# Attention and experts on eight cores: the first stretch regrouped, with split idle products on TensorE

**Profile.** How to read it: one execution, slowest core, us unless ns; L and a number is a source line. 1 busy time by engine, 2 the same in 40 slices (tenths; PEclk the granted TensorE clock), 3 DMA queues, 4 the chain that set the end, 5 groups by cost and what they waited for, 6 DMA issues and landing times.

```text
span 285.4 us, 5087 instructions; the slowest of 8 cores (284.1 to 285.4 us)
## 1 busy us (share of the span) xinstructions
PE 267.3 (94%) x1427; PEld 226.5 (79%) x1427; DVE 208.5 (73%) x384; ACT 178.0 (62%) x226; POOL 86.5 (30%) x113
## 2 busy tenths in 40 slices
PE   1497999989999999999999999999999999998986
PEld 1285789978878888888888888888888899996766
DVE  4587865686878668868888888889888544566871
ACT  2676665555665675576556766666666677754661
POOL 5268576760000000000000699999500000000210
PEclk9999999999999999999999999999999999999999
DMA  5950000000000000000039100000000000000000
GB/s 154 240 105 3 0 0 2 0 4 0 0 2 1 0 2 1 0 2 0 0 92 288 65 0 3 0 0 3 1 0 2 1 0 2 0 3 0 0 5 20
DMA packets 3875, 7.16 MB, mean 25 GB/s; under 512 B 620, under 2 KB 2440, under 8 KB 3464
## 3 DMA queue, kind: packets, MB, share of 16 engines
q1 hardware_dynamic: 3848, 6.84, 8.7%
HBM read 6.69 MB, written 0.13 MB: 24 GB/s over the span
## 4 chain that ended last, share of the span: by engine, by line
PE 87%; DMA 3%; DVE 3%; issue 3%; ACT 2%; SPq 1%; DVEq 0%; ACTq 0%
PE psum L1179 11%; PE psum L1314 10%; PE psum L1313 10%; PE psum L1315 10%; PE psum L1345 10%; PE psum L1346 10%; PE psum L1355 10%; DMA wk<-wk_dram 3%; PE psum L1108 3%; PE psum L1253 2%; PE psum L1096 2%; PE psum L1102 1%; DVE max_parts L842 1%; PE psum L1241 1%; PE psum L1430 1%
## 5 line engine op out<-in xcount | busy, mean ns | idle before, releaser
L842 DVE TENSOR_REDUCE max_parts<-psum 128x1 f32<-128x512 f32 x128 | 86.7, 689 | 33.9 <-PE psum L1179 31.1
L667 ACT ACTIVATE probs<-psum 128x1024 f32<-128x1024 f32 x63 | 64.8, 1028 | 63.9 <-PE psum L1315 62.6
L356 DVE TENSOR_TENSOR p_low<-probs,p_high 128x1024 fp32r<-128x1024 f32 x58 | 74.8, 1289 | 10.3 <-ACT p_high L672 9.5
L672 ACT CAST p_high<-probs 128x1024 fp32r<-128x1024 f32 x63 | 66.3, 1053 | 8.8
L1313 PE MATMUL psum<-q_high,zt_high 128*128 128x512 f32 (+1 forms) x160 | 59.8, 373 | 0.0
L1314 PE MATMUL psum<-q_low,zt_high 128*128 128x512 f32 (+1 forms) x160 | 55.7, 348 | 0.0
L1315 PE MATMUL psum<-q_high,zt_low 128*128 128x512 f32 (+1 forms) x160 | 55.6, 348 | 0.0
L1345 PE MATMUL psum<-p_high,zv_high 128*128 128x512 f32 (+1 forms) x160 | 53.4, 347 | 0.0
L1346 PE MATMUL psum<-p_high,zv_low 128*128 128x512 f32 (+1 forms) x160 | 53.4, 347 | 0.0
L1179 PE MATMUL psum<-zt_high,q_high 128*128 128x512 f32 x128 | 51.0, 401 | 1.7 <-DVE max_parts L842 1.3
L1355 PE MATMUL psum<-p_low,zv_high 128*128 128x512 f32 (+1 forms) x160 | 40.4, 350 | 0.0
(11 more groups left out here) (146 smaller groups left out, 287.6 us busy)
## 6 DMA issues: line engine op xcount, KB each, us to landing
w<-w_dram SPq DMA_DIRECT2D x3, 1024.0 KB, 10.7
x<-x_dram SPq DMA_DIRECT2D x4, 256.0 KB, 4.0
wv<-wv_dram SPq DMA_DIRECT2D x1, 512.0 KB, 11.0
wout_pairs<-wout_dram SPq DMA_DIRECT2D x2, 256.0 KB, 9.7
wmod<-wmod_dram SPq DMA_DIRECT2D x1, 256.0 KB, 8.8
wk<-wk_dram SPq DMA_DIRECT2D x1, 256.0 KB, 9.4
wq_t<-wq_t_dram SPq DMA_DIRECT2D x1, 256.0 KB, 10.1
wk<-wk_dram SPq DMA_DIRECT2D x1, 192.0 KB, 8.6
```

The source lines that it names most:

```text
L356: engine.tensor_tensor(p_low[:, s % SLOTS, :], probs[:, s % 2, :], p_high[:, s % SLOTS, :].bitcast(F32), ALU.subtract).then_inc(low_ok[by], 1)
L667: act.activation(probs[:, s % 2, :], psum[:, SCORE + 2 * (s % 2):SCORE + 2 * (s % 2) + 2, :] .rearrange("p a n -> p (a n)"), ACT.Exp, scal ...
L672: act.copy(p_high[:, s % SLOTS, :], probs[:, s % 2, :]).then_inc(high_ok, 1)
L842: dve.tensor_reduce(max_parts[:, g % 2, n:n + 1], aux_bank(work), AX_X, ALU.max).then_inc(aux_taken, 1)
```

**Starting point.**

| what | us |
| --- | --- |
| median of 3 runs | 287.08 (286.75 to 287.26) |
| profiled execution, slowest core | 286.95, span 285.4 |
| busy PE / DVE / ACT / POOL | 267.3 / 208.5 / 178.0 / 86.5 |
| TensorE's share of the chain that ended last | 87% |
| granted TensorE clock, all windows read | 1.00 |
| ACT table loads in the first stretch | 1.28 at 1.06 us and 1.28 at 8.48 us |
| ACT rounding copy of a step (L672) | 1.05 |
| ACT copy of 128 x 512 out of PSUM | about 0.59 |
| ACT reads of the later modulation (L604 to L606) | 0.18, 0.20, 0.41 |
| PE later modulation (L1270, L1272) | 0.34 and 0.55 in the chain |
| PE fourth weight product (L1102 x4) | 1.10 in the chain |

**Task.**

```python
mod = (silu(c) @ wmod).reshape(1, 6, 1, -1)
sa, ca, ga, sb, cb, gb = (mod[:, i] for i in range(6))   # ga, gb: sign kept, size at least 0.25
h = layernorm(x) * (1 + ca) + sa                  # x: 1 x 2048 x 128
q, k, v = split(h @ W_qkv)                        # 16 heads of 64
a = softmax(q @ k.T / 8) @ v
x = x + ga * (a @ W_out)
h = layernorm(x) * (1 + cb) + sb
x = x + gb * top2_of_8_experts(h)                 # silu(h @ W1) * (h @ W2) @ W3, hidden 256
```

**Patch.** Roots: VectorE computes statistics, aggregates and `half_var`; the Newton step goes to GpSimd, and ScalarE takes a third of the normalising. Silu of the condition is made from an exponential (ScalarE) and a reciprocal (VectorE), so that one table is loaded. The low part of the turned rows is no longer staged: TensorE turns the low part of the values (`zv_low`), and ScalarE copies it out. 8 units run before step 0. The second queries, the later modulation and the fourth weight product move into steps 0 and 1. Idle products are added on TensorE at two places, each as two products of 64 rows, in two row groups and two banks.

```diff
-START_UNITS = UNITS_H + 1
-UNITS_BY_STEP = [3] + [4] * 5 + [3] * 2 + [2] * (STEPS - 8)
+START_UNITS = UNITS_H
+UNITS_BY_STEP = [4] * 6 + [3] * 2 + [2] * (STEPS - 8)
-NORM_BY = [["dve", "pool", "pool", "pool"]] * (KEY_CHUNKS - 1) + [["dve", "dve", "pool", "pool"]]
+NORM_BY = [["pool", "pool", "pool", "dve"]] + [["dve", "dve", "act", "act"]] * 2 + [["dve", "dve", "pool", "act"]]
-START_FILLS = {"mods": 0, "bk_first": 4, "m_first": 5, "own": 2, "bk0": 1, "q0": 7, "z0": 0, "m0": 3, "z1": 1, "mods2": 6,
-               "z2": 2, "z3": 3, "q1": 6, "m1": 7}
+START_FILLS = {"mods": 0, "bk_first": 4, "own": 2, "m_first": 5, "z0": 0, "q0": 7, "z1": 1, "z2": 2, "bk0": 6, "z3": 3,
+               "low0": 0, "m0": 6, "low1": 2, "q1": 6, "low2": 7, "low3": 7, "mods2": 7, "m1": 7}
+IDLE_BANKS, IDLE_WORK = (START_FILLS["z1"], START_FILLS["z3"]), (11, 5)
...
             rows_in(0)
...
             wk_pairs(0)
+            wq_pairs(0)
             rows_in(1)
-            wq_pairs(0)
...
# GpSimd
+            def chunk_root(n):
...
+                pool.tensor_scalar(minus, mv[:, tiles, 0], -1.0, None, ALU.mult).then_inc(chunk_steps, 1)
+                pool.wait_ge(root_ok, n + 1)
+                pool.tensor_tensor(w, r, r, ALU.mult).then_inc(chunk_steps, 1)
+                pool.tensor_tensor(cube, r, v, ALU.mult).then_inc(chunk_steps, 1)
+                pool.tensor_scalar(more, r, 1.5, None, ALU.mult).then_inc(chunk_steps, 1)
+                pool.wait_ge(chunk_steps, CHUNK_OPS * n + 3)
+                pool.tensor_tensor(cube, cube, w, ALU.mult).then_inc(chunk_steps, 1)
+                pool.wait_ge(chunk_steps, CHUNK_OPS * n + 5)
+                pool.tensor_tensor(r, cube, more, ALU.add).then_inc(chunk_steps, 1)
+                pool.wait_ge(chunk_steps, CHUNK_OPS * n + 6)
+                pool.tensor_tensor(minus, minus, r, ALU.mult).then_inc(chunk_steps, 1)
+            chunk_root(0)
+            normalise(0)
+            chunk_root(1)
+            chunk_root(2)
+            chunk_root(3)
+            normalise(3)
             for n in range(KEY_CHUNKS):
+                values_low(n)
...
# ScalarE
-            act.preload_act_table_set("silu_and_others")
+            act.preload_act_table_set("natural_log_exp_and_others")
...
+            turned_tokens(0)
+            normalise(1)
+            chunk_root(3)
+            start_queries(0)
+            turned_tokens(1)
+            normalise(2)
+            turned_tokens(2)
+            values_high(1)
             key_weights(slice(1, 4), filled_by("bk0")[:, 0:3 * P], act_took)
+            normalise(3)
+            turned_tokens(3)
+            values_high(2)
+            turned_lows(0)
             query_key_weights(slice(1, 2), filled_by("m0")[:, 0:2 * P], act_took)
+            values_high(3)
+            turned_lows(1)
...
                 act.activation(probs[:, s % 2, :], ...ACT.Exp, scale=DH ** -0.5).then_inc(expd, 1)
+                if s == 0:
+                    start_queries(1)
+                    turned_lows(2)
+                elif s == 1:
+                    turned_lows(3)
...
                 act.copy(p_high[:, s % SLOTS, :], probs[:, s % 2, :]).then_inc(high_ok, 1)
+                if s == 1:
+                    act.activation(c_wide[:, :], ones[:, :], ACT.Copy, scale=silu_c[:, 1:2]).then_inc(c_wide_ok, 1)
+                    later_modulation()
+                    query_key_weights(slice(2, 4), filled_by("m1"), act_took)
...
# TensorE
+            def keep_busy(times):
+                for _ in range(times):
+                    for h in range(2):
+                        rows = slice(DH * h, DH * (h + 1))
+                        pe.matmul(psum[:, IDLE_BANKS[h], 0:P], ident[rows, :], ones[rows, :], start=True, stop=True,
+                                  tile_position=(DH * h, 0))
+            pe.wait_ge(consts, 3)
+            keep_busy(IDLE_WORK[0])
...
+            keep_busy(IDLE_WORK[1])
             bank = fill("bk_first")
...
+            maximum(0)
+            maximum(1)
+            turn_tokens(2)
+            maximum(2)
+            maximum(3)
+            bank = fill("bk0")
...
+            turn_tokens(3)
+            maximum(4)
+            maximum(5)
+            turn_lows(0)
+            bank = fill("m0")
...
+            maximum(6)
+            maximum(7)
+            turn_lows(1)
             turn_maxima(0)
...
-                    pe.matmul(bank, zt_high[:, keys], step_queries(q_high, s), start=True, stop=False)
-                    pe.matmul(bank, zt_high[:, keys], step_queries(q_low, s), start=False, stop=False)
+                    pe.matmul(bank, zt_high[:, keys], step_queries(q_low, s), start=True, stop=False)
+                    if g == 0 and n == 0 and t % (STEPS_G // 2) == 0:
+                        pe.wait_ge(neg_ok, t // (STEPS_G // 2) + 1)
+                    pe.matmul(bank, zt_high[:, keys], step_queries(q_high, s), start=False, stop=False)
...
                 scores(s, 1)
                 for w in work[1:2]:
                     aux_fill(w)
+                if s == 0:
+                    start_queries(1)
+                    turn_lows(2)
+                elif s == 1:
+                    turn_lows(3)
+                    later_modulation()
+                    bank = fill("m1")
+                    query_key_weights(bank, range(2, 4)).then_inc(filled, 1)
                 if s >= LAG:
                     values_high(s - LAG)
```

More of the change, by code:

```diff
@@ L55 @@
 NEVER = -3.0e38
-CHUNK_ROOT_STEPS, ROOT_STEPS = 4, 3
+CHUNK_OPS, ROOT_STEPS = 7, 3
 LAG = 2
@@ L135, in build_program @@
         stats, mv = sb("stats", [P, KT, 6]), sb("mv", [P, KT, 2])
-        log_var, rstd, half_var, newton, shift = (sb(n, [P, KT]) for n in ("log_var", "rstd", "half_var", "newton", "shift"))
+        log_var, rstd, half_var, newton, shift, root_cube, root_more = (
+            sb(n, [P, KT]) for n in ("log_var", "rstd", "half_var", "newton", "shift", "root_cube", "root_more"))
         max_parts = sb("max_parts", [P, 2, UNITS_G])
@@ L183, in build_program @@
         silu_c_ok, c_wide_ok = sem("silu_c_ok"), sem("c_wide_ok")
-        stats_ok, mv_ok, log_ok, root_ok, root_steps = (
-            sem(n) for n in ("stats_ok", "mv_ok", "log_ok", "root_ok", "root_steps"))
+        stats_ok, mv_ok, log_ok, root_ok, half_ok, chunk_steps, root_steps = (
+            sem(n) for n in ("stats_ok", "mv_ok", "log_ok", "root_ok", "half_ok", "chunk_steps", "root_steps"))
+        exp_c_ok, silu_steps = sem("exp_c_ok"), sem("silu_steps")
         shift_ok = sem("shift_ok")
         norm_own = sem("norm_own")
-        normed = {by: sem(f"norm_{by}") for by in ("dve", "pool")}
+        normed = {by: sem(f"norm_{by}") for by in ("dve", "pool", "act")}
         y_ok = sem("y_ok")
@@ L442, in _ @@
             pool.memset(wout_pairs[:, :, :], 0.0).then_inc(consts, 1)
[L445 to L448, removed]
-            for n in range(KEY_CHUNKS):
[L451 to L454, removed]
@@ L457, in _ @@
-            pool.wait_ge(zv_high_ok, 1)
-            pool.tensor_tensor(zv_low[:, :, :], z_aug[:, :, :], zv_high[:, :, :].bitcast(F32), ALU.subtract
-                               ).then_inc(zv_low_ok, 1)
+            def chunk_root(n):
+                tiles = slice(4 * n, 4 * n + 4)
+                r, v, w, cube, more, minus = (a[:, tiles] for a in (rstd, half_var, newton, root_cube, root_more, shift))
+                if n == 0:
+                    pool.wait_ge(mv_ok, 1)
+                pool.wait_ge(half_ok, n + 1)
+                pool.tensor_scalar(minus, mv[:, tiles, 0], -1.0, None, ALU.mult).then_inc(chunk_steps, 1)
[9 more added lines that the diff above has]
+                pool.tensor_tensor(minus, minus, r, ALU.mult).then_inc(chunk_steps, 1)
@@ new lines, in normalise, with values_low @@
+            def normalise(n):
+                pool.wait_ge(chunk_steps, CHUNK_OPS * n + 6)
+                for t in [t for t in norm_tiles["pool"] if t // 4 == n]:
+                    pool.tensor_scalar(z_aug[:, t, 1:P], x[:, t, 1:P], mv[:, t, 0:1], rstd[:, t:t + 1], ALU.subtract, ALU.mult
+                                       ).then_inc(normed["pool"], 1)
+            def values_low(n):
+                tiles = slice(4 * n, 4 * n + 4)
+                if n == 0:
+                    for by, tiles_by in norm_tiles.items():
+                        if sum(t < 4 for t in tiles_by):
+                            pool.wait_ge(normed[by], sum(t < 4 for t in tiles_by))
+                    pool.wait_ge(consts, 6)
+                    pool.tensor_copy(zv_high[:, tiles, :], z_aug[:, tiles, :]).then_inc(zv_high_ok, 1)
+                pool.wait_ge(zv_high_ok, n + 1)
+                pool.tensor_tensor(zv_low[:, tiles, :], z_aug[:, tiles, :], zv_high[:, tiles, :].bitcast(F32), ALU.subtract
+                                   ).then_inc(zv_low_ok, 1)
@@ L554, in start_queries, with modulation @@
                 act.copy(q_high[:, BANK * g:BANK * (g + 1)], filled_by(f"q{g}")).then_inc(act_took, 1)
```

(170 more changed lines are left out.)

41 lines of the change are left out of this document (8 added, 33 removed).

**Estimate beforehand.** Up to step 0 a chain through VectorE, ScalarE and TensorE bounds the kernel, then a nearly full TensorE. The sum -3.6 + 4.0 + 3.2 - 0.8 = +2.8 us gave 289.9, taken as 289.6 us, range 287.0 to 291.6.

**After the run.** Run time went up by 4.1%.

| | before | after |
| --- | --- | --- |
| median | 287.07 us (286.75 to 287.26) | 299.2 us (296.74 to 299.94) |
| ratio, 95% interval | 1 | 1.0409 (1.0348 to 1.0469) |
| profiled execution | 286.95, span 285.4 (core 6) | 296.74, span 295.1 (core 3) |
| spans of the eight cores | 284.1 to 285.4 | 293.1 to 295.1 |
| first score product of step 0, eight cores | 25.8 to 27.2 | 26.7 to 29.8 |

The kernel became 4.1% slower, 12.1 us. The profiled execution is the shortest of the four of after, so the trace shows 9.7 us of it. One execution of the last experiment's kernel, of 324.3 us, ran with four cores at a lower clock; it counts in that kernel's median and not in its ratio.

A forecast was written before the change was run, and what follows sets the result against it.

The forecast's parts named there:

- The walk that let step 0 begin 3.6 us earlier: Head, walked along VectorE through statistics, tiles and 5.1 us of reductions: step 0 begins near 23.6 us, 3.6 earlier.
- TensorE is not what this stretch waits for: Up to step 0: idle products should give back the half rate (1.71 against 0.86 us), but TensorE is not the bound.
- The stand of 3.2 us in step 1: Step 1: TensorE waits for ScalarE's widened column and copies, then for the weight product's bank; about 3.2 us.
- The 4.0 us of moved and added work: TensorE behind step 0's start: second queries, two low tile groups, later modulation, fourth weight product, one unit; 4.0 us more.
- The 0.8 us of idle that the sum took back: TensorE's idle in the two stretches from step 0 on (0.47 and 0.33 us), now filled: -0.8 us.

The follow-up runs named there:

- the last experiment's kernel: Whole idle products fill the head's gaps on TensorE, against the kernel with later modulation, fourth weight product and widened column back ahead of step 0: ratio 1.0103.

**Why the prediction missed.**

The direction was right, the size was not: 289.6 us (287.0 to 291.6) was forecast, 299.2 measured. The main cause of the measured slowdown is what the change puts into step 1: the later modulation and the fourth weight product, each behind a wait for ScalarE, in TensorE's in-order list. With these, and the widened column that they need, back ahead of step 0 the kernel took 291.64 us, 7.6 of the 12.1 us less. The terms one by one:

- **The walk that let step 0 begin 3.6 us earlier failed, and it is the largest miss, 3.8 us.** Step 0 (its first score product) began at 27.4 us in the trace, against 27.2 before. The roots did come early (the reductions of the maxima began at 16.9 instead of 20.3 us), but I took the eight reductions as one block of 5.1 us behind the statistics, and they took 9.4 us, since the turned chunks that feed them came late. I followed one engine where the chain changes engines at each chunk: GpSimd's root, ScalarE's last tile, TensorE's turn, ScalarE's copy. ScalarE's last tile stood behind a copy of key weights, and that behind a product of TensorE; in the kernel with the moved work back ahead of step 0, moving the tile ahead of the copy brought 2.2 us (291.64 to 289.42).
- **"TensorE is not what this stretch waits for" was half right.** The idle products doubled the rate of the early products (2.05 to 1.10 us) and leaving them out changed nothing that can be measured (298.68 against 299.2 us). But behind them the head has gaps of 1 to 1.7 us on TensorE, and on some cores the rate falls again in them. The slowest core sets the time: step 0 began between 26.7 and 29.8 us on the eight cores, before between 25.8 and 27.2. In the kernel with the moved work back ahead of step 0, filling the gaps with products brought 1.6 us (0.3 to 3 by the intervals).
- **The stand of 3.2 us in step 1 was right:** 2.3 us for the widened column and 0.7 us for the bank, 3.0 us. With the column made early 1.3 us of the first was left, as the bank was then the last to come.
- **The 4.0 us of moved and added work were right at full rate and were sized at the wrong rate.** I had no term for what standing does to TensorE's clock. Behind the stand the granted clock was 0.50 until 44.3 us on the profiled core: modulation 2.06 instead of 0.9 us, weight product 2.05 instead of 1.1. The latter was so on all eight cores; the modulation ran at full rate on four of them (0.69 instead of 1.20 us for its second part). With idle products in the stand the same stretch took 6.0 instead of 7.9 us. The scores of step 0, at half rate on the profiled core, cost 1.4 us more: 10.5 us from step 0 to the modulation, 9.1 on cores at full rate.
- **The 0.8 us of idle that the sum took back was 0.5 us in this stretch.** From step 0 to the first value product TensorE was idle for 0.5 us in the kernel before (the other 0.3 lies behind that product); in the changed one it was idle for 3.1, which is the two stands. With the moved work ahead of step 0 the idle time was 1.1 us: more work alone did not fill it.

Summed on the profiled core, from step 0 to the first value product: 8.3 us of busy TensorE before; stands 3.0; half rate 1.9 + 1.4; work added and moved, less the third query product (0.97), which leaves this stretch, 3.0; makes 17.6, and 18.4 were measured, so 0.8 us is not placed. The forecast lengthened this stretch by 4.0 + 3.2 - 0.8 = 6.4 us, and it grew by 9.7: 3.3 too few, beside the 3.8 of the head. That this equals the cost of the clock is chance: the query product that left and what is not placed about cancel.

The rest of the 12.1 us in the medians, 2.4 us, is not in a trace: the profiled execution was the shortest of the four. In the other three the slowest core had a mean granted clock of 0.960, against 0.977 here, so more time at the lower level is a likely part of it. In the kernel with filled stands, whose head is the same, step 0 was seen as late as 30.0 us, so a later head is a likely place; that was not measured for these executions.

Behind stands of 2.3 and 0.7 us the weight product took 2.05 us, and 1.13 us when the stands were filled; the early query products took 2.05 us with no idle products ahead of them and 1.10 us with them. The Trainium skill, in "TensorE: Matmul & The Clock Gate", section "Part 1: The HAM clock gate", says of TensorE's clock that "the default state is throttled, and activity releases the throttle"; these numbers agree. Its section "HAM oscillation — how this bites in real kernels" tells of a kernel whose waits for data between bursts of products bring TensorE back to the lower level in each tile. The weight product agrees, here behind waits for ScalarE; the modulation, which on four of the eight cores came out of the stand of 2.3 us at full rate, shows that not every stand of that length does it.

What stays open: how the 7.6 us divide between the stands, the half rate behind them and the half rate in step 0, by runs and not by the sum of one trace; what order and clock bring together in the head; whether two products of 64 rows serve worse or better than one whole product, and how much the turned low tiles (four groups of 0.44 us) cost against the copies they replace.

**What to carry to other kernels.**

In a list that an engine works through in order, each item moved into a full stretch must have its inputs ready there: look up the last producer of each, and the bank it needs, before counting only its length. A wait on TensorE is to be priced twice, once as standing and once as what comes behind it at the lower clock, and on eight cores the worst core sets the time. And a chain that hops between engines at each chunk is to be followed chunk by chunk; the sum over one engine's own work is only its lower bound.

**What the runs showed of the hardware.**

- The column of the granted clock can read 1.00 where products take twice as long: in the kernel before four query products took 1.71 us at 15.17 and 0.86 at 22.92 us, both under 1.00. Where the trace holds a fall, as in after from 37.9 us, the column and the durations agree (0.50; 2.05 against 1.10 us).
- The same program keeps the upper level on some cores and loses it on others: in the kernel with the moved work ahead of step 0 and ScalarE's last tile ahead of its copy of key weights, cores 2 and 6 had a mean of 1.000 and spans of 284.9 and 284.5 us, core 5 had 0.981 and 288.0 us.
- A stand of the same length ends at either level: behind 2.31 or 2.32 us the second part of the modulation took 1.20 us on three cores of after, 1.18 on one and 0.69 on four. All eight took 2.04 or 2.05 us for the weight product behind the next stand, of 0.73 us.
- The idle products of 64 rows in two row groups went by at 0.07 us per record (20 in 1.39 us), where whole products of the same width, also at full rate, took 0.12 us per record (14 in 1.73 us).
